# Two joints of a six-block decoder: where row maxima are split and sent, and where first router logits are taken

### What is the reference?

```python
x = _layernorm(x + _L0_attn_ref(x, ...))            # a0: grouped attention with rotary embedding
x = _layernorm(x + _L0_xattn_ref(x, ctx_2048, ...)) # c0: cross attention, 8 heads, with projections
x = _layernorm(x + _L0_ffn_ref(x, ...))
x = _layernorm(x + _L1_attn_ref(x, ...))
x = _layernorm(x + _L1_xattn_ref(x, ctx_2048))      # c1: cross attention, 16 heads, no projections
x = _layernorm(x + _L1_ffn_ref(x, ...))             # f1: mixture of experts

# c1
weight = softmax(einsum('bct,bcs->bts', q * scale, k * scale))
a = einsum('bts,bcs->bct', weight, v)

# f1
logits = flat @ router_w.T
_, topk_idx = top_k(logits + router_bias, K)
sg = einsum('nd,sfd->nsf', flat, sh_gate_w)         # shared experts: gate, up, down
su = einsum('nd,sfd->nsf', flat, sh_up_w)
out = out + einsum('nsf,sdf->nd', silu(sg) * su, sh_down_w)
```

### Which lines change?

In a0 the split of unit 1 of the next block moves ahead of a rotation in the last step, and its sending moves from the end of a0 to the head of c0's SyncE queue. In c1 the first two logits and the first low part of the weights are taken ahead of the last reciprocal, and the second low part ahead of the last layer norm. Where there is no projection (c1), the last tile is stored by SyncE, not by GpSimd. In the mixture the store of the row of zeros moves behind the copies of tiles 4 and 5.

```diff
@@ cross_attention, attend, SyncE
+                    if tail:
+                        send_max(sp, 0, 1)
                     for dst, src in [(minus_half, half_d)] + ([(wo, wo_d), (bo, bo_d)] if PROJ else []):
                         sp.dma_start(dst[:, :], src).then_inc(const_ld, 16)
@@
                     if lead:
                         lead.load_more(sp)
+                    if not PROJ:
+                        sp.wait_ge(x_done, B)
+                        sp.dma_start(x_out[B - 1:B, :, :].rearrange("o p t -> p (o t)"), x_new[:, (B - 1) % 2, :]
+                                     ).then_inc(last_stored, 16)
+                        sp.wait_ge(last_stored, 16)
@@ VectorE
                         if b == B - 2:
+                            if lead:
+                                lead.first_logits(dve)
                             reciprocals(B - 1)
                         finish_norm(b, b)
@@ GpSimd
                     power(B - 1)
-                    store_x(B - 1, B - 1)
-                    pool.wait_ge(x_stored, 16 * B)
+                    if PROJ:
+                        store_x(B - 1, B - 1)
+                    pool.wait_ge(x_stored, 16 * (B if PROJ else B - 1))
@@ gate_attention, Lead (what c0 leads into)
+            def first_logits(self, dve):
+                pass
@@ grouped_attention, SyncE
                 head.send_unit(sp, 0)
                 store_part(sp, k_stack, 1, B - 1)
-                head.send_unit(sp, 1)
                 sp.wait_ge(next_v_stored, 16 * B)
@@ grouped_attention, GpSimd
                     if b >= 3:
                         low(pool, 1, b - 3)
+                    if b == B - 1:
+                        head.split_unit(pool, 1)
                     rotate(pool, 2, b)
...
                     if b == B - 1:
                         head.place(pool)
                 low(pool, 2, B - 1)
-                head.split_unit(pool, 1)
@@ mixture, Lead
+            def first_logits(self, dve):
+                take_logits(dve, 0)
+                take_logits(dve, 1)
+                weights_lo(dve, 0)
+
             def logits(self, dve):
-                for b in range(TOK):
-                    take_logits(dve, b)
-                    if b == 1:
-                        weights_lo(dve, 0)
+                take_logits(dve, 2)
+                take_logits(dve, 3)
+                weights_lo(dve, 1)
 
             def weights_low(self, dve):
-                weights_lo(dve, 1)
+                pass
@@ mixture, ScalarE
-                act.wait_ge(zero_row_set, 1)
-                act.dma_start(y_rows[SLOTS:SLOTS + 1, :], x_new[0:1, 0, :]).then_inc(zero_stored, 16)
@@
                     if n == 0:
                         take_x_t(act, 4)
                         take_x_t(act, 5)
+                        act.wait_ge(zero_row_set, 1)
+                        act.dma_start(y_rows[SLOTS:SLOTS + 1, :], x_new[0:1, 0, :]).then_inc(zero_stored, 16)
                     silu(n)
```

More of the change, by code:

```diff
@@ L135, in cross_attention @@
         s1_ps, st_ps, o_ps = ph.ps_shared([(f"{tag}_s1", [P, 2, 2, L]), (f"{tag}_st", [P, BANKS, L]), (f"{tag}_o", [P, L])])
-        names = ("const_ld passed_dve passed_pool passed_sp minus_set minus_ld maxes_zero v_ones v_placed s1_full max_done st_full "
+        names = ("const_ld last_stored passed_dve passed_pool passed_sp minus_set minus_ld maxes_zero v_ones v_placed s1_full max_done st_full "
                  "exp_done av_done o_copied o_moved sums_moved recip_done recip_stored recip_moved o_normed proj_full "
                  "m_turned m_step y_done ln_step rstd_done x_done x_stored").split()
-        (const_ld, passed_dve, passed_pool, passed_sp, minus_set, minus_ld, maxes_zero, v_ones, v_placed, s1_full, max_done, st_full,
+        (const_ld, last_stored, passed_dve, passed_pool, passed_sp, minus_set, minus_ld, maxes_zero, v_ones, v_placed, s1_full, max_done, st_full,
          exp_done, av_done, o_copied, o_moved, sums_moved, recip_done, recip_stored, recip_moved, o_normed, proj_full,
```

### Where does the old version spend its time?

How to read it: one execution, slowest core, us unless ns; L and a number is a source line. 1 busy time by engine, 2 the same in 40 slices (tenths; PEclk the granted TensorE clock), 3 DMA queues, 4 the chain that set the end, 5 groups by cost and what they waited for, 6 DMA issues and landing times. The chain is left out here.

```text
span 3158.4 us, 57436 instructions
## 1 busy us (share of the span) xinstructions
PE 2900.5 (92%) x21643; PEld 1712.2 (54%) x21644; DVE 2091.5 (66%) x2694; ACT 1634.8 (52%) x2788; POOL 930.8 (29%) x1389
## 2 busy tenths in 40 slices
PE   7999879999899799999999997999999997989997
PEld 4444323333567578888887773222222226767775
DVE  5777878998644544444553458999999963741177
ACT  4555537777455533333333331899999983321132
POOL 3555433333200010212112455233333320001164
PEclk9999979999999999999999998999999997999998
DMA  4233526555410244544541224233333333359985
GB/s 124 80 101 103 159 76 160 155 160 152 136 33 20 71 149 124 162 136 142 173 130 51 84 81 145 78 96 96 96 96 96 98 91 111 127 174 392 353 255 172
DMA packets 370693, 413.61 MB, mean 131 GB/s; under 512 B 61729, under 2 KB 247073, under 8 KB 369186
## 3 DMA queue, kind: packets, MB, share of 16 engines
q1 hardware_dynamic: 221552, 258.35, 26.3%
q10 hardware_dynamic: 126338, 94.40, 9.7%
q0 software_dynamic: 22528, 57.19, 5.8%
HBM read 299.82 MB, written 108.92 MB: 129 GB/s over the span
## 5 line engine op out<-in xcount | busy, mean ns | idle before, releaser
L557 ACT ACTIVATE c_probs<-c_st 128x512 f32<-128x512 f32 x1536 | 834.7, 597 | 174.0 <-PE c_st L473 162.6
L247 DVE TENSOR_REDUCE c_maxes<-c_s 128x2 f32<-128x1024 f32 x753 | 882.1, 1211 | 43.7 <-PE c_s L237 42.2
L490 PE MATMUL c_o<-c_probs,c_v_aug 128*32 128x256 f32 x6144 | 498.8, 397 | 46.4 <-ACT c_o_raw L567 28.5
L237 PE MATMUL c_s<-c_k_st,c_q_st 48*128 48x512 bf16 (+1 forms) x1506 | 331.6, 438 | 43.6 <-DVE c_maxes L247 24.5
L473 PE MATMUL c_st<-c_q_st,c_k_st 51*128 51x512 bf16 (+1 forms) x1536 | 321.9, 395 | 7.9 <-DVE c_y L604 5.1
L490 PEld LDWEIGHTS c_o<-c_probs,c_v_aug 128*32 128x32 f32 x6144 | 124.6, 108 | 318.6 <-issue 214.4
L237 PEld LDWEIGHTS c_s<-c_k_st,c_q_st 48*128 48x128 bf16 (+1 forms) x1506 | 96.4, 125 | 368.5 <-issue 252.9
L3345 DVE TENSOR_TENSOR f_w_lo<-f_w_raw,f_w_hi 128x1536 fp32r<-128x1536 f32 x64 | 116.8, 1826 | 96.2 <-ACT f_w_hi L3321 96.1
L473 PEld LDWEIGHTS c_st<-c_q_st,c_k_st 51*128 51x128 bf16 (+1 forms) x1536 | 143.6, 128 | 58.7 <-issue 23.9
L3321 ACT ACTIVATE f_w_hi<-f_w_raw 128x1536 fp32r<-128x1536 f32 x64 | 95.2, 1488 | 85.4 <-PE f_out_ps L3311 43.8
L3670 POOL CAST f_parts<-f_ctx 128x512 bf16<-128x512 f32 x16 | 13.8, 862 | 399.4 <-DMA f_ctx<-in_ctx 399.4
(11 more groups left out here) (491 smaller groups left out, 5891.5 us busy)
## 6 DMA issues: line engine op xcount, KB each, us to landing
f_w_raw<-in_f_win ACTq DMA_DIRECT2D x88, 256.0 KB, 3.1
f_w_raw<-in_f_wup ACTq DMA_DIRECT2D x88, 256.0 KB, 3.4
f_w_raw<-in_f_wdown ACTq DMA_DIRECT2D x88, 256.0 KB, 3.7
c_o_dram<-c_o_raw SPq DMA_DIRECT2D x64, 256.0 KB, 2.7
f_x<-x_dram SPq DMA_DIRECT2D x48, 256.0 KB, 3.8
c_k_dram<-f_parts ACTq DMA_DIRECT2D x96, 128.0 KB, 2.7
c_q_dram<-a_parts SPq DMA_DIRECT2D x96, 128.0 KB, 2.4
c_q_st<-c_q_dram SPq DMA_DIRECT2D x128, 96.0 KB, 2.2
```

Of the source, the lines that this page charges most:

```text
L237: mm = nc.tensor.matmul(out[:, half, :], q_st[r:r + ROWS, s, i, tt * P:(tt + 1) * P], k_st[r:r + ROWS, s, i, :], start=True, stop=True)
L247: nc.vector.tensor_reduce(maxes[:, j % 2, :].rearrange("p (h r) -> p h r", h=2)[:, :, i * KT + tt], s1_ps[:, i, :, :] if pair is None else ...
L490: mm = nc.tensor.matmul(o_ps[32 * h:32 * h + 32, queries], v_aug[:, (j // NG) % NBS, st, head_of(j, h), :], probs[:, (st * 4 + i * 2 + hal ...
L557: nc.scalar.activation(probs[:, e % 8, :], st_ps[:, st_bank(j, e), :], ACT.Exp).then_inc(exp_done, 1)
```

### How fast was the old version?

| | |
|---|---|
| time, median of 3 runs | 3165.44 us (3157.51 to 3169.2) |
| profiled execution: its own time | 3160.55 us |
| profiled execution: span | 3158.4 us |
| PE busy, matmuls | 2900.5 us (92%) |
| VectorE (DVE) busy | 2091.5 us (66%) |
| ScalarE (ACT) busy | 1634.8 us (52%) |
| GpSimd (POOL) busy | 930.8 us (29%) |
| DMA | 413.61 MB, mean 131 GB/s |

### What happened to the run time?

Run time stayed within half a per cent, down by 0.4%.

| | before | after |
|---|---|---|
| median of 20 runs | 3166.15 us (3147.47 to 3194.04) | 3152.45 us (3136.75 to 3168.27) |
| profiled execution: span | 3158.4 us | 3143.6 us |

The ratio after to before is 0.996, 95% interval 0.9943 to 0.9977: 12.7 us shorter, between 7.3 and 18.0 us. It is a little faster, and less than the 0.5% that the forecast asked for a clear change. The forecast was 3155.5 us, range 3146 to 3163.

A forecast was written before the change was run, and what follows sets the result against it. The prediction took the barrier after the last engine's drain to set the time at both joints, and PE the pace elsewhere. Savings of 6.8 and 3.0 us sum to 9.8 of 3165.4 us: predicted 3155.5 us, range 3146 to 3163.

The forecast's parts named there:

- First joint: Passage from a0 to c0: SyncE's queue ends last and should end some 7.1 us earlier; 6.8 us counted as saved.
- the last k part: End of a0: the split ahead of the rotation may push GpSimd's rest and this part by a few tenths of a us.
- The sends at the head of the next queue: Start of c0: the four sends (2.72 us) head its queue, but unit 1 needs them only a unit later.
- Second joint: Passage from c1 to the mixture: 2.3 us from the last tile's store and 0.7 us on ScalarE, 3.0 us counted.
- The last tile's store: End of c1: issued by SyncE it lands at 2625.1, where GpSimd's landed near 2627.4; 2.3 us earlier.
- restart of 2.67 us: Time from last instruction to restart at the first joint, used at the second to place the landing of GpSimd's store.
- The early logits: End of c1: they pull PE's gate product forward by some 3 us, keeping PE ahead of the store, itself off the path.
- The row of zeros: Start of the mixture: ScalarE no longer waits 1.17 us for it but pays half a microsecond for its issue later; 0.7 us.
- chance of 0.82: Whole kernel: chance of a time within 0.5%; faster by over 0.5% had 0.16, slower by over 0.5% had 0.02.

### Why was the prediction right, and where its steps missed?

**Main cause.** The kernel got shorter because at the passage from the first attention to the cross attention (the first joint) all engines wait at a barrier for the last one, the SyncE queue, and that queue no longer waits for the row maxima of the cross attention's second unit (unit 1) nor sends them ahead of the barrier. PE's pause fell from 14.91 to 7.98 us. With this passage alone changed the pause was 7.98 us too, and the ratio of the whole times was 0.9978 (0.9958 to 0.9998), which is 7.0 us, though the plain medians lay only 1.1 us apart; with the other passage alone changed the kernel was not measurably faster (1.0016, 0.9994 to 1.0039). The direction is shown, just, by the whole times; the size, 6.9 us, is shown by the traces.

**First joint, 6.8 us forecast, 6.93 us measured.** The forecast said that the SyncE queue ends last and that each microsecond it saves is kept. The step was right: from the transposed maxima of unit 1 to PE's first product it was 10.37 to 10.46 us in all five kernels with both moves, and 17.38 us in the two with neither. With the early split kept and the sending put back ahead of the barrier it was 13.77 us. So the earlier split is worth 3.6 us and the moved sending 3.3 us. The rotation behind the split began 0.3 us later in relation to the maxima (2.20 before, 2.53 after), and the last k part 0.2 us later, as forecast. The sends at the head of the next queue delayed nothing: from PE's first product of c0 to its first value product it is 6.73 us before and after.

**Second joint, 3.0 us forecast, 3.39 us in the profiled execution, but 1.1 to 3.4 us over the three kernels that have both its moves and SyncE's store.** This is the passage from the second cross attention (c1) to the mixture. That the forecast sum came near is luck: errors of opposite sign, and the most favourable of the traces.

- *The last tile's store* was taken as worth 2.3 us: landing near 2627.4 us, and then a restart of 2.67 us as at the first joint. The trace has that store land 2.3 us after its issue at 2622.92, so at 2625.2, and SyncE's store land after 2.0 us. The restart came 4.8 us behind GpSimd's landing and 2.0 us behind SyncE's. So the step that failed is the restart of 2.67 us, carried over from a block whose last work was SyncE's; SyncE's store was also put at 2.7 us to its landing, from a median of c1's stores, and took 2.0. The term was undersized: the store is worth 3.7 us. With only this store given back to GpSimd, the way from the last normalized tile to the mixture's first copy was 8.40 us, against 4.65 us. The Trainium skill, "DMA: Bandwidth & Descriptors", section "Specifications", puts the first byte of a transfer at about 1 us from GpSimd and 0.6 us from SyncE; by that the two landings should differ by an estimated 0.4 us, and here they differ by 0.3. That is the small part; most of the gain lies between the landing and the restart.
- *The early logits* of the mixture's router were said to keep PE ahead of the store and to cost nothing. The first half holds as far as that late work would end the block: with the logits and the low parts late, the mixture began 1.4 us later than the store alone would have it, held by PE's share or by ScalarE's last weight load, which ended 1.0 us behind PE. The second half failed. The early low parts of the weights free the raw buffers, and ScalarE then loads 1.5 MB of new weights just as the reciprocals of the last softmax make their round trip through DRAM. That 32 KB store and that reload landed in 1.8 and 2.9 to 3.2 us in every kernel without the early loads, and in 3.2 to 3.9 and 3.3 to 5.4 us in the four kernels with them; the last normalized tile began 17.1 to 17.5 us behind c1's last copy without them and 18.95 to 21.8 us with them. With the loads alone held back it was 17.40 us again. So the early logits and weights cost 1.4 to 4.7 us and give 1.4: on balance nothing, or a loss. The profiled execution of the changed kernel was the luckiest of the four. The Trainium skill, "DMA: Bandwidth & Descriptors", section "Latency and other measured facts", says that access to HBM takes 0.2 us on average and 2 us at high load, and that this is the greater part of a transfer's fixed cost; the trace agrees in kind, as a 32 KB store landed 1.4 to 2.1 us later under the loads. Whether slower access or the DMA engines that the loads share make this difference is not shown.
- *The row of zeros* gave 1.07 us and not 0.7: the half microsecond that its issue was to cost later did not appear. ScalarE's next copy began 0.97 us behind the first one in both kernels, so the issue ran beside them.

**The whole, 9.8 us forecast.** The joints account for 8.0 us (6.9 and 1.1) to 10.3 us (6.9 and 3.4). The measured gain is 12.7 us with an interval of 7.3 to 18.0, so they lie in it, below its middle. How large the gain looks depends on which executions of the kernel before it is held against: the 20 beside the changed kernel have a median of 3166.15 us, and 23 others, taken beside the experiments, 3161.66 us, from which the changed kernel's 3152.45 is 9.2 us away. So what lies above the joints needs no cause in the change, but none was isolated for it. The granted clock is where single executions differ: the one of the changed kernel had no second stretch at half clock in c0, the one of the kernel before had one of 10 us, the one with the first passage alone one of 20 us. That the shorter pause always brings a shorter stretch at half clock was tried and fell: from PE's first product of c0 it lasted 25 us in the changed kernel, and 28 us in the kernel with only the first passage changed, as before. That it does so on average stays open: with the short pause it lasted 24 to 28 us in five traces, with a longer one 28 us in all three. The mean granted clocks show no sign of it. With the first passage alone changed their mean over 12 executions was 0.9660, against 0.9656 over 23 of the kernel before, and 7 us less at half clock would alone raise it by an estimated 0.001. The chance of 0.82 for a time within 0.5% fits: 0.4%.

### What carries over to other kernels?

At a barrier find the one engine or queue that ends last and look at what it waits for: work that the next block needs only a unit later goes behind the barrier, and its source ahead of work that others can wait for. Then ask what each engine's new slack lets go: here an engine off the path freed two buffers, and the loads that followed slowed a small round trip through DRAM on the path by at least as much as the earlier work had won. Where single executions scatter by more than the change is worth, measure between two marks next to it that all kernels share.

### What did the runs show of the hardware beyond what was expected?

**GpSimd as the last issuer costs more than its transfer.** The same 256 KB store landed 2.3 us after GpSimd's issue and 2.0 us after SyncE's, but the engines restarted 4.8 to 4.9 us behind the one and 2.0 us behind the other. The traces don't show what fills the 2.9 us between; GpSimd's way out of the block is the likely place, which was not isolated.

**The granted clock scatters the time by more than the change is worth.** Of 20 executions of the changed kernel the shortest took 3136.75 us at a mean granted clock of 0.973, the longest 3168.27 us at 0.963. In each of four kernels (20, 12, 12 and 23 executions) a mean clock higher by 0.001 goes with a time shorter by 2.3 to 3.0 us: an estimate from a straight line through their times and clocks. The stage c0 has the same instructions on PE in all kernels, and its value products spanned 383.2 to 405.6 us in eight of them. Three groups on that line, from the kernel before, the changed one, and the one with only the second joint changed; behind the shapes' count stand the durations, and the first and last start in us:

```profile
L490 PE MATMUL c_o<-c_probs,c_v_aug x2048: 376/403/634, 433.3 to 825.3; 128*32 128x256 f32 x187
```
```profile
L497 PE MATMUL c_o<-c_probs,c_v_aug x2048: 376/403/635, 427.8 to 815.2; 128*32 128x256 f32 x187
```
```profile
L495 PE MATMUL c_o<-c_probs,c_v_aug x2048: 376/403/634, 433.1 to 838.7; 128*32 128x256 f32 x187
```

The busy times by stretch, of the kernel with only the second joint changed and then of the changed kernel (stretch and its length, busy us of each engine, granted clock, share of DMA, GB/s):

```profile
460.00:500.00 40.00, 38.29 (x268) 13.74 (x266) 29.25 (x31) 26.19 (x49) 10.42 (x22) 0.74 0.48 136
740.00:780.00 40.00, 34.85 (x216) 12.04 (x218) 25.37 (x29) 20.67 (x39) 11.50 (x26) 0.69 0.50 139
```
```profile
460.00:500.00 40.00, 36.34 (x320) 14.15 (x316) 34.18 (x36) 30.52 (x58) 13.78 (x26) 1.00 0.58 155
740.00:780.00 40.00, 36.98 (x302) 14.05 (x302) 34.81 (x38) 27.89 (x52) 15.78 (x32) 0.87 0.31 94
```

The slower execution has 0.74 and 0.69 of the full clock where the faster has 1.00 and 0.87: it fell to the half level (1.2 GHz) in parts of these stretches, although PE was busy for 38.3 and 34.9 of their 40 us. After PE's first product of c0 the half level lasted 24 to 28 us in all eight profiled executions, and in six of them it came back 20 to 24 us later, for 7 to 20 us. What begins and ends such a stretch was not found.
